# Low part of each head's output is subtracted on VectorE in place of GpSimd

## The chip, the cores and the metric

The program runs on the 8 cores of one Trainium2 chip. Each core handles one image of the batch, and the cores exchange nothing. The metric is the device time in microseconds (us) of the slowest core; the median of three runs is 516.34 us, the lowest 515.42 us.

Each core has five engines that run side by side and wait for each other by semaphores: PE (TensorE, matrix products into PSUM), ACT (ScalarE), DVE (VectorE), POOL (GpSimd) and SP, which here issues most DMAs. Each works through its own list of instructions strictly in order.

## What is computed

Two attention layers in a row on an image of 512 channels x 1024 positions, 8 heads of 64 channels, all in float32. Per layer:

```
xn = group_norm(x, 32 groups)
q, k, v = 1x1 convolutions of xn, split into 8 heads of 64 channels
w = softmax(q^T k / sqrt(64))          # 1024 x 1024 per head
a = w v                                # 64 x 1024 per head
out = x + proj(a) + bias
```

## The kernel before

**Numbers in parts.** Matrix products run on operands that are rounded to a shorter format. To keep float32 accuracy, an operand is split into a high part (the rounded value) and a low part (the value minus its high part), and a product is summed over three pairs of parts. The splitting is the main work of ACT, DVE and POOL.

**Tiling.** A layer has 64 blocks, g = 0 to 63: eight heads of eight query tiles of 128 rows. For block g:

- PE makes 128 x 1024 scores (`scores`, L963) in one of two pairs of PSUM banks. `scores(g)` waits until ACT has read block g-2 (`s_exp`).
- DVE takes the negative row maximum (`row_max`, L744).
- ACT takes the exponential with the row sum (`exp`, L527), into `probs` in SBUF.
- DVE inverts the row sum (`row_inverse`, L750).
- POOL scales the row (`normalise`, L389), then splits its first 256 columns (`split_pair`, L401 and L404), which DMAs then transpose.
- PE transposes the other 768 columns three blocks later (`transpose(g-3)`, L980) in two banks of three 128 x 128 tiles. Each bank must first be free: bank b waits for `s_plow`, the end of DVE's read of that bank in the block before.
- ACT rounds each bank into `probs_t` (`probs_high`, L538), and DVE subtracts it for the low part (`probs_low`, L756, two instructions per block).

**Head outputs.** Every fourth block a half head is finished (index k, 16 per layer, 64 channels x 512 positions). PE sums the products with v in `ps_pv` (L999 to L1020). ACT copies one half (`copy_out`, L549), DVE adds the other (`out_sum`, L775) into the SBUF tensor `head_out`, ACT rounds that into the high part in `va` (`out_high`, L558), and POOL subtracts it for the low part in `va` (`split_out`, L423), which releases `s_o`. `out_sum(k+1)` waits for `s_o` of k, as `head_out` is a single buffer. The projection on PE (`project_out`, L1059) waits for `s_o` too.

**Other work in the loop.** PE projects q and k of the next head (L903). ACT and DVE round and split these (L493, L764) and the next weights: at g = 12, 20, 28, 36, 44 of each layer and at 52 of the first a q/k weight (L678 and L680, 256 columns each), at g = 24, 32, 40, 48 an output weight (L682, 512 columns).

**Order.** It is written out by hand. In block g, DVE does `probs_low(g-3)`, `row_inverse(g-1)`, `row_max(g)`, then the weight if one is due; POOL does `normalise(g-1)`, `split_pair(g-1)`, then `split_out` if one is due. `SPLIT_OUT_AT` sets its blocks: 12, 16, 20, ... 60 for k = 0 to 12, then 64 and 66; the last (k = 15) comes behind the loop.

**End of a layer.** After the loop DVE does `out_sum(15)` and then `add_residual(0)`, `add_residual(1)`, ... (L782), each on a finished projection tile. PE, after three short pieces of projection, goes on to `project_out(5, ...)`, which waits for `s_y` of `add_residual(0)`.

Of the kernel before, what the change touches and what calls it, by code (L numbers as in the profile page):

```python
# [5 lines left out]
F32 = mybir.dt.float32  # L6
# [3 lines left out]
ALU = mybir.AluOpType  # L10
# [11 lines left out]
HEADS, CH = 8, 64  # L22
# [3 lines left out]
G = HEADS * QT  # L26
LAG = 3
HALF = 512
# [55 lines left out]
def attention_blocks(nc, x, weights, small, consts, out):  # L84
    ctx = ExitStack()
    with ctx:
# [251 lines left out]
        @block.gpsimd  # L338
        def _(pool):
            def gn_rstd(m, ct):  # L340

                if m == 0 and ct == 0:
                    pool.wait_ge(s_half, 1)
                pool.wait_ge(s_gvar, CT * m + ct + 1)
                nc.gpsimd.tensor_tensor(g_rstd[:, ct:ct + 1], g_var[:, ct:ct + 1], minus_half[:, :],
                                        ALU.pow).then_inc(s_rstd, 1)

            def gn_apply(m, ct, *parts):

                pool.wait_ge(s_coef, CT * m + ct + 1)  # L350
                if ct >= LAG:
                    pool.wait_ge(s_xlow, parts_done(m, ct - LAG, 1))
                if m:
                    pool.wait_ge(s_trans, 2 * G * m)
                    pool.wait_ge(s_ptwo, G * m)
                for part in parts or (0, 1):
                    cols = part_cols(part)
                    nc.gpsimd.tensor_scalar(x_norm[:, ct % LAG, cols], xin[:, ct, cols], g_scale[:, ct:ct + 1],
                                            g_shift[:, ct:ct + 1], ALU.mult, ALU.add).then_inc(s_applied, 1)

            def weight_low(n, i):

                pool.wait_ge(s_whigh, units_done(n, i))
                parts = unit_parts(i)
                nc.gpsimd.tensor_tensor(parts[:, 1, :], raw[:, i % RAW, :], parts[:, 0, :].bitcast(F32),
                                        ALU.subtract).then_inc(s_wlow, 1)

            gn_rstd(0, 0)
            gn_apply(0, 0)
            pool.wait_ge(s_wlow, 1)  # L370
            weight_low(-1, FIRST_V)
            gn_rstd(0, 1)
            gn_apply(0, 1, 0)
            weight_low(-1, FIRST_V + 1)
            gn_apply(0, 1, 1)
            gn_rstd(0, 2)
            gn_apply(0, 2)
            gn_rstd(0, 3)
            gn_apply(0, 3, 0)
            weight_low(-1, FIRST_V + 2)  # L380
            gn_apply(0, 3, 1)
            weight_low(-1, FIRST_V + 3)

            for n in range(N):
                def normalise(g):

                    s = g % LAG
                    pool.wait_ge(s_inv, G * n + g + 1)
                    nc.gpsimd.tensor_scalar(probs[:, s, :], probs[:, s, :], row_inv[:, g % 4:g % 4 + 1], PROB_SCALE,  # L389
                                            ALU.mult, ALU.mult).then_inc(s_norm, 1)  # L390

                def split_pair(g):

                    s, before = g % LAG, G * n + g - LAG
                    pool.wait_ge(s_norm, G * n + g + 1)
                    if before >= 0:

                        pool.wait_ge(s_pair[before % 4], 16 * (before // 4 + 1))  # L400
                    nc.gpsimd.tensor_scalar(pair[:, s, 0, :], probs[:, s, 0:CD], 1.0, 1.0, ALU.mult,  # L401
                                            ALU.mult).then_inc(s_pone, 1)
                    pool.wait_ge(s_pone, G * n + g + 1)
                    nc.gpsimd.tensor_tensor(pair[:, s, 1, :], probs[:, s, 0:CD], pair[:, s, 0, :],  # L404
                                            ALU.subtract).then_inc(s_ptwo, 1)

                def v_last(t):

                    pool.wait_ge(s_vtwo, KD * n + t + 1)
                    nc.gpsimd.tensor_tensor(v_third[:, :, t, :], v_rest[:, t, :].rearrange("p (h c) -> p h c", h=HEADS),  # L410
                                            v_two[:, :, t, CH:P], ALU.subtract).then_inc(s_vthird, 1)

                def split_out(k, before, count):

                    h = k // 2
                    r = slice(CH * (h % 2), CH * (h % 2) + CH)
                    cols = slice(HALF * (k % 2), HALF * (k % 2) + HALF)
                    pool.wait_ge(before, count)  # L420

                    pool.wait_ge(s_ohigh, NG * n + k + 1)
                    nc.gpsimd.tensor_tensor(a_view[r, h // 2, 1, cols], head_out[r, :],  # L423
                                            a_view[r, h // 2, 0, cols].bitcast(F32), ALU.subtract).then_inc(s_o, 1)
                    pool.wait_ge(s_o, NG * n + k + 1)

                for t in range(KD):
                    v_last(t)
                for g in range(G + LAG):
                    if 1 <= g <= G:  # L430
                        normalise(g - 1)
                        split_pair(g - 1)
                    if g in SPLIT_OUT_AT:
                        split_out(SPLIT_OUT_AT[g], s_ptwo, G * n + min(g, G))
                split_out(NG - 1, s_ptwo, G * n + G)
                if n < N - 1:

                    pool.wait_ge(s_wlow, units_done(n, FIRST_NEXT))
                    for ct in range(CT - 1):
                        weight_low(n, FIRST_V + ct)  # L440
                    for ct in range(CT):
                        if ct == CT - 1:
                            weight_low(n, FIRST_V + CT - 1)
                        gn_rstd(n + 1, ct)
                        gn_apply(n + 1, ct)
# [156 lines left out]
        def _(dve):  # L602
# [120 lines left out]
            for n in range(N):  # L723
# [43 lines left out]
                def out_sum(k):  # L767
# [4 lines left out]
                    if NG * n + k:  # L772
# [2 lines left out]
                    nc.vector.scalar_tensor_tensor(head_out[r, :], ps_pv[0:CH, :], 1.0 / PROB_SCALE, head_half[:, :],  # L775
                                                   ALU.mult, ALU.add).then_inc(s_osum, 1)

                def add_residual(j):

                    o = OUT_TILES[j][0]  # L780
                    dve.wait_ge(s_proj, NP * n + j + 1)
                    nc.vector.scalar_tensor_tensor(out_tile(j), out_bank(j), par[:, n, P_BIAS + o:P_BIAS + o + 1],  # L782
                                                   out_tile(j), ALU.add, ALU.add).then_inc(s_y, 1)
# [10 lines left out]
                for g in range(G + LAG):  # L794
# [8 lines left out]
                        row_inverse(g - 1)  # L803
                    if g < G:
                        row_max(g)
                    if g in SPLIT_AT and (n < N - 1 or SPLIT_AT[g] < FIRST_NEXT):
                        weight_low(n, SPLIT_AT[g])
                    if g == PARTIAL_AT:

                        dve.wait_ge(s_partial, n + 1)  # L810
                        nc.vector.tensor_tensor(out_tile(0), ps_qk[:, :], out_tile(0), ALU.add).then_inc(s_joined, 1)
                out_sum(NG - 1)
                for j in range(3):
                    add_residual(j)
                if n == N - 1:
# [418 lines left out]
```

## Time and profile before

| | before |
|---|---|
| median of the runs | 516.34 us |
| the profiled execution | 517.34 us |
| its span, first to last instruction (slowest core) | 515.0 us |
| PE busy in the span | 501.3 us (97%) |
| DVE busy | 405.1 us (79%) |
| POOL busy | 361.4 us (70%) |
| ACT busy | 366.8 us (71%) |

The profile lists, for each instruction, its start, its duration, its engine and line, and what ended the idle time ahead of it. The span of 515.0 us is part of the execution's 517.34 us; 2.3 us lie around it. PE's busy time is modelled, so a high share alone does not say that PE is at its limit; what matters is whether it waits. A wait of another engine costs time only if PE is late because of it.

### The profile page before, as it was taken

What the parts mean: (1) busy time and instruction counts of PE and PEld (TensorE: products, weight loads), DVE (VectorE), ACT (ScalarE), POOL (GpSimd) and SP (SyncE); (2) the same over time, 40 slices, a digit from 0 to 9 for tenths busy, and PEclk for the clock granted to TensorE, in tenths of its full rate; (3) what the DMA queues carried; (4) which work ended last, traced back from release to release, by engine and by line L of the source; (5) the groups of instructions that cost most, each with busy time, mean ns of one, the idle gap of its engine ahead of it and who ended that gap; (6) DMA issues with size and microseconds to landing.
All of it is one profiled execution on the core that took longest, in us unless ns stands there. A gap on an engine that the chain in (4) does not pass through costs nothing.

```text
span 515.0 us, 8676 instructions; the slowest of 8 cores (510.9 to 515.0 us)
## 1 busy us (share of the span) xinstructions
PE 501.3 (97%) x2689; PEld 380.9 (74%) x2689; DVE 405.1 (79%) x743; ACT 366.8 (71%) x705; POOL 361.4 (70%) x456
## 2 busy tenths in 40 slices
PE   7999899999999999999999999999999999999997
PEld 3688677777777777767777876777777777776775
DVE  3764889898999898985596378989898989988733
ACT  2364868888888888876244577888888888887730
POOL 1560878888888888888164167888879888888830
PEclk9799999999999999999999999999999999999999
DMA  7225565657576565622020546555575655552204
GB/s 225 93 60 127 102 131 113 134 114 135 133 139 138 128 130 124 133 42 49 4 62 21 123 112 124 112 124 104 128 135 133 135 105 122 113 112 45 42 20 163
DMA packets 91291, 55.25 MB, mean 107 GB/s; under 512 B 73072, under 2 KB 73200, under 8 KB 91248
## 3 DMA queue, kind: packets, MB, share of 16 engines
q1 hardware_dynamic: 90816, 54.29, 48.2%
q10 hardware_dynamic: 432, 0.42, 0.3%
q8 instruction: 22, 0.36, 0.3%
q14 instruction: 21, 0.17, 0.1%
HBM read 10.65 MB, written 2.10 MB: 25 GB/s over the span
## 4 chain that ended last, share of the span: by engine, by line
PE 85%; DVE 8%; ACT 2%; issue 1%; DMA 1%; POOL 1%; SPq 0%; POOLq 0%; ACTq 0%
PE ps_s L963 20%; PE ps_t L980 15%; PE ps_qk L903 13%; PE ps_pv L1020 9%; PE ps_s L1059 5%; PE ps_pv L999 5%; PE ps_s L914 4%; PE ps_s L939 4%; PE ps_pv L1010 3%; PE ps_pv L1005 3%; DVE neg_max L744 3%; PE ps_qk L1059 2%; DMA xin<-x 1%; ACT probs L527 1%; PE ps_t L939 1%
## 5 line engine op out<-in xcount | busy, mean ns | idle before, releaser
L389 POOL TENSOR_SCALAR probs<-probs,row_inv 128x1024 f32<-128x1024 f32 x128 | 143.8, 1123 | 62.9 <-DVE row_inv L750 56.6
L744 DVE TENSOR_REDUCE neg_max<-ps_s 128x1 f32<-128x1024 f32 x128 | 154.1, 1204 | 0.0
L527 ACT ACTIVATE probs<-ps_s,neg_max 128x1024 f32<-128x1024 f32 x128 | 143.4, 1120 | 10.1 <-DVE neg_max L744 7.3
L963 PE MATMUL ps_s<-k_lh,q_parts 128*128 128x512 f32 x512 | 149.0, 412 | 0.6 <-ACT probs L527 0.5
L756 DVE TENSOR_TENSOR probs_t_low<-ps_t,probs_t 128x384 f16<-128x384 f32 x256 | 129.5, 546 | 4.0 <-ACT probs_t L538 3.6
L538 ACT ACTIVATE probs_t<-ps_t 128x384 fp32r<-128x384 f32 x256 | 111.6, 489 | 25.8 <-PE ps_t L980 24.7
L980 PEld LDWEIGHTS ps_t<-cst,probs 128*128 128x128 f32 x768 | 90.1, 140 | 28.0 <-issue 6.0
L980 PE MATMUL ps_t<-cst,probs 128*128 128x128 f32 x768 | 106.0, 274 | 4.5 <-DVE probs_t_low L756 3.8
L963 PEld LDWEIGHTS ps_s<-k_lh,q_parts 128*128 128x128 f32 x512 | 86.9, 189 | 12.5 <-ACT probs L527 1.3
L404 POOL TENSOR_TENSOR pair<-probs,pair 128x256 f16<-128x256 f32 x128 | 87.0, 680 | 10.7
L903 PE MATMUL ps_qk<-xn,wqk 128*128 128x512 f32 x336 | 86.1, 391 | 0.0
L903 PEld LDWEIGHTS ps_qk<-xn,wqk 128*128 128x128 f32 x336 | 63.1, 188 | 14.4
L401 POOL TENSOR_SCALAR pair<-probs 128x256 f16<-128x256 f32 x128 | 54.4, 425 | 14.2 <-DMA pair_t<-pair 3.3
L423 POOL TENSOR_TENSOR va<-head_out,va 64x512 fp32r<-64x512 f32 x32 | 41.0, 1281 | 19.5 <-ACT va L558 17.3
L750 DVE RECIPROCAL row_inv<-row_sum 128x1 f32<-128x1 f32 x128 | 20.8, 162 | 40.3 <-ACT probs L527 40.0
L1020 PE MATMUL ps_pv<-probs_t,va 128*128 128x512 f32 x192 | 50.0, 395 | 0.0
L549 ACT ACTIVATE head_half<-ps_pv,par 64x512 f32<-64x512 f32 x32 | 21.9, 685 | 29.4 <-PE ps_pv L1020 29.4
L1020 PEld LDWEIGHTS ps_pv<-probs_t,va 128*128 128x128 f32 x192 | 36.1, 188 | 8.5
L1059 PE MATMUL ps_s<-va,wvp 128*128 128x512 f32 x150 | 37.8, 398 | 0.5 <-DVE xin L782 0.5
L775 DVE SCALAR_TENSOR_TENSOR head_out<-ps_pv,head_half 64x512 f32<-64x512 f32 x32 | 21.7, 680 | 19.7 <-ACT head_half L549 11.5
L493 ACT ACTIVATE qk_part<-ps_qk,qk_shift 128x512 fp32r<-128x512 f32 x30 | 20.7, 688 | 19.9 <-PE ps_qk L903 16.6
L1059 PEld LDWEIGHTS ps_s<-va,wvp 128*128 128x128 f32 x150 | 27.3, 188 | 6.9 <-DVE xin L782 1.3
(75 smaller groups left out, 515.9 us busy)
## 6 DMA issues: line engine op xcount, KB each, us to landing
k_lh<-qk_part SPq DMA_DIRECT2D x64, 128.0 KB, 2.3
q_parts<-qk_part SPq DMA_DIRECT2D x32, 256.0 KB, 3.1
q_parts<-qk_part SPq DMA_DIRECT2D x64, 128.0 KB, 3.2
raw<-weights SPq DMA_DIRECT2D x31, 256.0 KB, 3.3
pair_t<-pair SPq DMA_TRANSPOSE x128, 2.5
out<-xin SPq DMA_DIRECT2D x8, 256.0 KB, 2.3
xin<-x SPq DMA_DIRECT2D x3, 512.0 KB, 10.6
xin<-x SPq DMA_DIRECT2D x2, 256.0 KB, 6.8
```

Source lines behind the costliest of these rows:

```text
L389: nc.gpsimd.tensor_scalar(probs[:, s, :], probs[:, s, :], row_inv[:, g % 4:g % 4 + 1], PROB_SCALE, ALU.mult, ALU.mult).then_inc(s_norm, 1)
L401: nc.gpsimd.tensor_scalar(pair[:, s, 0, :], probs[:, s, 0:CD], 1.0, 1.0, ALU.mult, ALU.mult).then_inc(s_pone, 1)
L404: nc.gpsimd.tensor_tensor(pair[:, s, 1, :], probs[:, s, 0:CD], pair[:, s, 0, :], ALU.subtract).then_inc(s_ptwo, 1)
L527: nc.scalar.activation(probs[:, g % LAG, :].rearrange("p (b n) -> p b n", b=2), ps_s[:, b:b + 2, :], ACT.Exp, bias=neg_max[:, g % 4:g % 4 ...
L538: nc.scalar.activation(probs_t[:, g // 4 % 2, KB * b:KB * b + KB, q:q + P], ps_t[:, b, 0:P * KB].rearrange("p (k q) -> p k q", k=KB), ACT. ...
L744: nc.vector.reduce_max(neg_max[:, g % 4:g % 4 + 1], ps_s[:, b:b + 2, :], AX.XY, negate=True).then_inc(s_max, 1)
L756: nc.vector.tensor_tensor(probs_t_low[:, g // 4 % 2, KB * b:KB * b + KB, q:q + P], ps_t[:, b, 0:P * KB].rearrange("p (k q) -> p k q", k=KB ...
L903: last = nc.tensor.matmul(ps_qk[:, :], wqk[:, h % 2, w, P * (j % CT):P * (j % CT) + P], xn[:, v, j % CT, HALF * k:HALF * k + HALF], start= ...
L963: last = nc.tensor.matmul(ps_s[:, b + k, :], q_parts[:, w, s, P * qt:P * qt + P], k_lh[:, s, HALF * k:HALF * k + HALF], start=w == 0, stop ...
L980: last = nc.tensor.transpose(ps_t[:, b, P * k:P * k + P], probs[:, g % LAG, P * c:P * c + P], ident)
L1020: last = nc.tensor.matmul(ps_pv[:, :], v_view[:, h, kt, :], probs_t[:, k % 2, kt, :], start=False, stop=kt == KP - 1)
L1059: mm = nc.tensor.matmul(bank, wvp[:, o, w, P * ct:P * ct + P], a_view[:, ct, v, HALF * k:HALF * k + HALF], start=i in firsts, stop=i in lasts)
```

## The change

`split_out` moves from POOL's list to DVE's. On POOL the instruction with its two waits disappears; on DVE the same subtraction stands behind `row_max(g)` of the same block and ahead of the weight, and the last one (k = 15) stands between `out_sum(15)` and `add_residual(0)`. It keeps its wait for ACT's `out_high` (`s_ohigh`) and its signal `s_o`. Nothing else changes.

```
-                def split_out(k, before, count):
-                    h = k // 2
-                    r = slice(CH * (h % 2), CH * (h % 2) + CH)
-                    cols = slice(HALF * (k % 2), HALF * (k % 2) + HALF)
-                    pool.wait_ge(before, count)
-                    pool.wait_ge(s_ohigh, NG * n + k + 1)
-                    nc.gpsimd.tensor_tensor(a_view[r, h // 2, 1, cols], head_out[r, :],
-                                            a_view[r, h // 2, 0, cols].bitcast(F32), ALU.subtract).then_inc(s_o, 1)
-                    pool.wait_ge(s_o, NG * n + k + 1)
...
-                    if g in SPLIT_OUT_AT:
-                        split_out(SPLIT_OUT_AT[g], s_ptwo, G * n + min(g, G))
-                split_out(NG - 1, s_ptwo, G * n + G)
...
+                def split_out(k):
+                    h = k // 2
+                    r = slice(CH * (h % 2), CH * (h % 2) + CH)
+                    cols = slice(HALF * (k % 2), HALF * (k % 2) + HALF)
+                    dve.wait_ge(s_ohigh, NG * n + k + 1)
+                    nc.vector.tensor_tensor(a_view[r, h // 2, 1, cols], head_out[r, :],
+                                            a_view[r, h // 2, 0, cols].bitcast(F32), ALU.subtract).then_inc(s_o, 1)
...
                     if g < G:
                         row_max(g)
+                    if g in SPLIT_OUT_AT:
+                        split_out(SPLIT_OUT_AT[g])
                     if g in SPLIT_AT and (n < N - 1 or SPLIT_AT[g] < FIRST_NEXT):
                         weight_low(n, SPLIT_AT[g])
...
                 out_sum(NG - 1)
+                split_out(NG - 1)
                 for j in range(3):
                     add_residual(j)
```

DVE's list before, from the row maximum of a block with a q/k weight to that of the next block:

```order
L744 TENSOR_REDUCE neg_max<-ps_s 128x1
L678 SCALAR_TENSOR_TENSOR wqk<-raw,wqk 128x4x64
L680 TENSOR_TENSOR wqk<-raw,wqk 128x4x64
L756 TENSOR_TENSOR probs_t_low<-ps_t,probs_t 128x3x128 x2
L750 RECIPROCAL row_inv<-row_sum 128x1
L744 TENSOR_REDUCE neg_max<-ps_s 128x1
```

The same place in the changed kernel, where lines stand some 17 higher up:

```order
L727 TENSOR_REDUCE neg_max<-ps_s 128x1
L768 TENSOR_TENSOR va<-head_out,va 64x512
L661 SCALAR_TENSOR_TENSOR wqk<-raw,wqk 128x4x64
L663 TENSOR_TENSOR wqk<-raw,wqk 128x4x64
L739 TENSOR_TENSOR probs_t_low<-ps_t,probs_t 128x3x128 x2
L733 RECIPROCAL row_inv<-row_sum 128x1
L727 TENSOR_REDUCE neg_max<-ps_s 128x1
```

The subtraction into `va` now stands ahead of the two weight instructions and of the two `probs_low`.

POOL's list at that place before, where L389, L401 and L404 belong to one block each time:

```order
L389 TENSOR_SCALAR probs<-probs,row_inv 128x1024
L401 TENSOR_SCALAR pair<-probs 128x256
L404 TENSOR_TENSOR pair<-probs,pair 128x256
L423 TENSOR_TENSOR va<-head_out,va 64x512
L389 TENSOR_SCALAR probs<-probs,row_inv 128x1024
```

In the changed kernel L423 is gone from POOL, and the next block's L389 follows L404 directly.

## Rows read from the trace of the kernel before

**Rows 1.** The page: span, and busy time of each engine (share, instructions).

```profile
span 515.0 us, 8676 instructions; the slowest of 8 cores (510.9 to 515.0 us)
PE 501.3 (97%) x2689; PEld 380.9 (74%) x2689; DVE 405.1 (79%) x743; ACT 366.8 (71%) x705; POOL 361.4 (70%) x456
```

**Rows 2.** Busy time by windows: twelve of four blocks each, 75.81 to 221.85 us.

```profile
sum 146.04, PE 145.92 PEld 112.30 DVE 131.38 ACT 124.91 POOL 121.84; mean PE 12.16 PEld 9.36 DVE 10.95 ACT 10.41 POOL 10.15
```

**Rows 3.** Groups by line: busy us, mean ns, idle time before, releaser.

```profile
L423 POOL TENSOR_TENSOR va<-head_out,va 64x512 fp32r<-64x512 f32 x32 | 41.0, 1281 | 19.5 <-ACT va L558 17.3
```

**Rows 4.** Timeline (start us, us, engine, line), first layer's g = 12, q/k weight.

```profile
82.77 1.20 DVE L744 TENSOR_REDUCE neg_max<-ps_s 128x1 f32<-128x1024 f32 x1
82.95 1.12 POOL L389 TENSOR_SCALAR probs<-probs,row_inv 128x1024 f32<-128x1024 f32 x1 [0.24 <-DVE row_inv L750]
...
83.89 0.45 DVE L678 SCALAR_TENSOR_TENSOR wqk<-raw,wqk 128x256 fp32r<-128x256 f32 x1
84.16 0.45 POOL L401 TENSOR_SCALAR pair<-probs 128x256 f16<-128x256 f32 x1
84.27 0.61 DVE L680 TENSOR_TENSOR wqk<-raw,wqk 128x256 fp32r<-128x256 f32 x1
84.69 0.72 POOL L404 TENSOR_TENSOR pair<-probs,pair 128x256 f16<-128x256 f32 x1
84.80 1.01 DVE L756 TENSOR_TENSOR probs_t_low<-ps_t,probs_t 128x384 f16<-128x384 f32 x2
...
86.25 0.82 PE L980 MATMUL ps_t<-cst,probs 128*128 128x128 f32 x6
86.82 1.17 PE L963 MATMUL ps_s<-k_lh,q_parts 128*128 128x512 f32 x4
```

**Rows 5.** Timeline, DVE and PE, second layer's g = 44, the last q/k weight.

```profile
429.76 1.01 DVE L756 TENSOR_TENSOR probs_t_low<-ps_t,probs_t 128x384 f16<-128x384 f32 x2
...
431.21 0.81 PE L980 MATMUL ps_t<-cst,probs 128*128 128x128 f32 x6
```

**Rows 6.** Timeline, first layer's g = 24, output weight; then second layer's g = 48.

```profile
120.69 0.71 DVE L682 TENSOR_TENSOR wvp<-raw,wvp 128x512 fp32r<-128x512 f32 x1
120.95 0.71 POOL L401 TENSOR_SCALAR pair<-probs 128x256 f16<-128x256 f32 x1
121.33 1.01 DVE L756 TENSOR_TENSOR probs_t_low<-ps_t,probs_t 128x384 f16<-128x384 f32 x2
...
122.77 0.81 PE L980 MATMUL ps_t<-cst,probs 128*128 128x128 f32 x6
...
441.68 1.01 DVE L756 TENSOR_TENSOR probs_t_low<-ps_t,probs_t 128x384 f16<-128x384 f32 x2
...
443.39 0.82 PE L980 MATMUL ps_t<-cst,probs 128*128 128x128 f32 x6
```

**Rows 7.** Timeline, first layer's g = 4: the one weight ahead of all `split_out`.

```profile
61.26 1.01 DVE L756 TENSOR_TENSOR probs_t_low<-ps_t,probs_t 128x384 f16<-128x384 f32 x2
...
61.95 0.92 PE L980 MATMUL ps_t<-cst,probs 128*128 128x128 f32 x6 [0.23 <-DVE probs_t_low L756]
```

**Rows 8.** Timeline, first layer's g = 60, no weight.

```profile
229.96 1.01 DVE L756 TENSOR_TENSOR probs_t_low<-ps_t,probs_t 128x384 f16<-128x384 f32 x2
...
231.18 0.82 PE L980 MATMUL ps_t<-cst,probs 128*128 128x128 f32 x6
```

**Rows 9.** Timeline, end of the first layer: the last half head, first residual, projection 5.

```profile
252.83 0.69 DVE L775 SCALAR_TENSOR_TENSOR head_out<-ps_pv,head_half 64x512 f32<-64x512 f32 x1 [4.76 <-ACT head_half L549]
...
253.55 0.75 DVE L782 SCALAR_TENSOR_TENSOR xin<-ps_s,par,xin 128x512 f32<-128x512 f32 x1
253.55 0.63 ACT L558 ACTIVATE va<-head_out 64x512 fp32r<-64x512 f32 x1 [0.75 <-DVE head_out L775]
...
254.35 5.74 PE L1059 MATMUL ps_s<-va,wvp 128*128 128x512 f32 x24 [0.22 <-DVE xin L782]
```

**Rows 10.** Waits: who waited for whom, us in total, times, longest.

```profile
DVE head_out L775 <- POOL va L423: 7.8, 2, 3.9
```

## The prediction

> **What bounds the kernel now.** I read the page first: PE is busy for 97% of the span, DVE for 79%, POOL for 70% [rows 1]. As PE's busy share is modelled, I then cut the loop into windows of four blocks, the rhythm in which a half head is finished. In twelve such windows PE is busy 145.92 of 146.04 us, and a window takes 12.17 us every time; DVE is busy 10.95 of it on average and POOL 10.15 [rows 2]. So in the loop PE sets the pace, nobody makes it wait, and relief for POOL has nothing to shorten there. What has to be found out is whether DVE, with 1.2 us to spare per window, can take one more instruction without making PE late. The timeline answers that, since PE waits for DVE at one place in every block: it can overwrite a bank of transposes only when `probs_low` has read it.
>
> **The change part by part.**
>
> *Taken from POOL*: 32 instructions of 1.28 us, 41.0 us [rows 3], and their waits. In the loop this gives nothing, as PE waits for no one. Elsewhere the only large wait for this instruction is DVE's `out_sum` of half head 14 in each layer, 7.8 us in two waits [rows 10]. There DVE has no earlier work, and `out_sum` must wait for ACT's copy anyway. I count 0, and for the bound at most these 7.8 us.
>
> *Added to DVE*: the subtraction on 64 x 512, both inputs in SBUF. The nearest row is L682, same operation, same 512 columns, same place behind `row_max`: 0.71 us [rows 6]. But what counts is how far `probs_low` moves, and there the rows show something. L401 on POOL takes 0.45 us at g = 12 and 0.71 us at g = 24, for the same work: at g = 24 it starts at 120.95 while DVE's L682 runs until 121.40, and it ends 0.26 us behind that [rows 6]. At g = 12 DVE's L678 ends at 84.34, which is POOL's L389 end (84.07) plus 0.27; L401 ends at 84.61, another 0.27 later; L680, started at 84.27 behind L401, ends at 84.88, again 0.27 later; L404 ends 0.53 behind that [rows 4]. These instructions, each with SBUF inputs only (DVE's with two), run one at a time, 0.27 us per 256 columns, in the order in which they start. The DVE instructions that read PSUM do not take part.
>
> The Trainium skill has this rule in SBUF — State Buffer, section "Who interferes with whom": a VectorE instruction with two SBUF inputs contends with a GpSimd instruction that reads SBUF, the pair of ports is an exclusive lock, and issue order decides who blocks. Hanging on that page: by it the sum is the 10.2 us worked out below, without such waiting it would be 5.1 us. The rows above agree with it, L401's 0.71 against 0.45 us.
>
> So at a block with a q/k weight I lay out the new order by the rows at g = 12 [rows 4]. L389 ends at 84.07. `split_out` stands where L678 stood and takes 0.53 (512 columns), to 84.60. L401 has waited since 84.16 and goes next, to 84.87. L678 follows to 85.14. L404 starts 0.08 behind L401's end (as 84.69 behind 84.61), at 84.95; L680 starts 0.07 ahead of L678's end (as 84.27 ahead of 84.34), at 85.07. L404 is first, by 0.12 (L401 was first by 0.11 in the row), and takes 0.53, to 85.67; L680 ends at 85.94 instead of 84.88. **`probs_low` moves by 1.06 us**, not by 0.63.
>
> At a block with an output weight the chain is `split_out` 0.53, L401 0.27, L682 0.53, where L682 alone was 0.53: **0.80 us**. At a block without a weight it is 0.53 and the 0.10 from the end of `row_max` (83.97) to that of L389: **0.63 us**.
>
> *What PE loses.* PE starts a bank 0.14 us after the `probs_low` that frees it: L756's first half ends at about 61.81 (half of its two instructions, 0.55), PE starts at 61.95 [rows 7]. The second bank starts half of 0.57 us behind the first (86.25 to 86.82 for six transposes), so at g = 12 PE wants it at 86.54; `probs_low` ends at 85.81, plus 0.14 is 85.95; **slack 0.58** [rows 4]. The same subtraction at the 11 q/k places gives 0.41 to 0.79, from 0.58 at the first to 0.59 at the last [rows 5], 5.81 together. Each slack is below 1.06, so PE loses 11 x 1.06 - 5.81 = **5.85 us**. At the 8 output places it is 0.57 at the first and 0.85 at the last [rows 6]; four lie below 0.80 (0.57, 0.69, 0.69, 0.70), which costs **0.55 us**. Without a weight, g = 60 has 0.36 [rows 8] and g = 56 0.34, against 0.63: about 0.29 x 4 = **1.16 us** over both layers. At g = 16, where DVE waits for ACT ahead of this pair, the slack is above 0.63: nothing.
>
> Does DVE catch up before the next `split_out`? By the rows the delay shrinks at every place where DVE was ahead of ACT or PE, and 1.2 us of spare time per window stand against 0.63 to 1.06 added, of which PE's own loss absorbs half. I take it that it does; if not, see the third rival.
>
> *End of a layer.* `add_residual(0)` starts at 253.55, right behind `out_sum(15)`; PE's projection 5 waits for it and starts at 254.35 [rows 9]. Now `split_out(15)` stands between. It needs ACT's `out_high`, 253.55 to 254.18, and then about 0.64, so `add_residual(0)` starts near 254.85 and PE near 255.65: **1.3 us**, in both layers 2.6 us. Behind the waiting instruction on DVE stand all other residuals and the next layer's statistics; PE is busy behind them, so nothing wins it back. Bounds: 1.2 (subtraction 0.55) to 1.45 us. At the last `split_out`, s_o itself comes sooner than before, but PE needs it only after projection 5.
>
> *Sum*: 5.85 + 0.55 + 1.16 + 2.6 = 10.2 us. The profiled execution took 517.34 us, of which 515.0 are the span; the median is 1.0 below it. The sum gives 527.5 for that execution and **526.5** against the median of 516.34, 2.0% more.
>
> **The rivals.**
>
> 1. *The second handover goes the other way*: L680 gets in ahead of L404 (the lead is only 0.12 us). Then `probs_low` moves by 0.53 at q/k blocks, only the five places with 0.41 to 0.43 pay, 0.55 us in all; with 0.55, 1.16 and 2.6 that is 4.9: 521.2. The case of no waiting at all (0.63 everywhere: 1.28 + 0.06 + 1.16 + 2.6 = 5.1) ends at the same time, 521.4. Against it: every start order in rows 4 and 6 was kept.
> 2. *All of it fits in the loop's slack*, and only the layer ends cost: 2.6 us, 518.9. For it: DVE's 1.2 us per window. Against it: slack at the bank, not spare time, decides, and 1.06 exceeds each of the 11.
> 3. *DVE becomes the bound* (clearly slower): it doesn't resynchronise within a window, and every move reaches PE in full: 11 x 1.06 + 8 x 0.80 + 6 x 0.63 + 2.6 = 24.4 us: 540.7. It decides once what is added exceeds the spare 1.2 us of a window. Against it: 1.06 is below that, if narrowly.
> 4. *Faster*: POOL's relief reaches the path, at most the 7.8 us of rows 10 less the 2.6 of the layer ends: 511.1. Against it: PE is not waiting for POOL there. The Trainium skill leans to this side (GPSIMD Engine Reference, section 4.1, Engine selection): an elementwise operation with two inputs belongs on VectorE, GpSimd being about twice as slow. The trace agrees on the price, 1.28 against 0.71 us; 32 x 0.57 is 18.2 us of engine time saved, but none of it is PE's.
>
> **How the numbers follow.** Forecast 0.60, first rival 0.19, second 0.10, third 0.07, fourth 0.04. The forecast's own range is 523.5 to 529.5 (0.2 us either way in the slack of each of the 11 q/k places is 2.2 us, and 0.8 for the rest). The range of 519.0 to 531.0 takes in the first rival and leaves out most of the others, 0.2. 2% is about what a measurement of this kernel tells from no change; it lies at 526.7. Of the forecast a little under half lies above it, 0.29, and the third rival adds 0.07: slower 0.36. Faster than 506.0 takes more than the fourth rival's 511.1: 0.02. The rest, 0.62, is within 2%.
>
> **What would show it.** In the changed profile: `split_out` on DVE at about 0.7 us behind `row_max`; L401 stretched to about 0.7 us there, L404 and the second weight instruction to about 0.8 us; the transposes of the block after next idle ahead of them by 0.3 to 0.65 us, released by `probs_low`, at 11 places; windows of four blocks at 12.17 or 12.8 us in turn; PE at the layer end waiting some 1.5 us for the first residual (0.22 before and 1.3 more). A time near 521 with L680 ahead of L404 would be the first rival; windows all longer than 12.9 us the third. Wrong in kind would be a PE that waits nowhere in the loop, or a POOL whose freed time moves PE forward.

## The result, and the profile after

The changed kernel took 522.26 us in the median of four runs (522.07 to 524.38). The ratio to the kernel before is 1.013, with a 95% interval of 1.0109 to 1.0151. On the 516.34 us of before that is 6.7 us more (5.6 to 7.8), within 2%; the two medians lie 5.9 us apart. In some executions the cores of a die show a lower granted clock and take longer, and these are left out of every median, ratio and mean here. The profiled execution took 524.38 us, 522.3 of them the span, where the kernel before had 517.34 and 515.0. In the changed kernel `row_max` is L727, `probs_low` L739, `split_out` L768, the q/k weight L661 and L663, the output weight L665, `copy_out` L532, `out_sum` L758, `out_high` L541, `add_residual` L775, the transposes L976, `scores` L959 and `project_out` L1055; POOL's lines have kept their numbers.

The page, in answer to [rows 1]:

```profile
span 522.3 us, 8617 instructions; the slowest of 8 cores (517.4 to 522.3 us)
PE 503.5 (96%) x2689; PEld 379.9 (73%) x2689; DVE 424.0 (81%) x775; ACT 369.3 (71%) x705; POOL 330.7 (63%) x424
```

POOL is busy 30.7 us less, DVE 18.9 more, and PE's share has fallen by a point. Where PE loses is seen in the windows of four blocks, in answer to [rows 2]. I cut them where PE is at the same point of its list as in the windows before, so that a window's length is what the four blocks took:

```profile
75.33:87.50 12.17, 12.17 (x71) 9.41 (x71) 11.16 (x21) 10.44 (x22) 9.06 (x12) 1.00 0.53 109
...
99.67:112.54 12.87, 12.43 (x72) 9.32 (x71) 11.82 (x21) 10.90 (x22) 8.77 (x12) 1.00 0.48 103
112.54:124.87 12.33, 12.33 (x72) 9.29 (x71) 11.47 (x21) 10.61 (x21) 8.65 (x12) 1.00 0.74 120
...
sum 148.77, PE 147.14 PEld 111.79 DVE 138.45 ACT 126.08 POOL 111.60; mean PE 12.26 PEld 9.32 DVE 11.54 ACT 10.51 POOL 9.30
```

The twelve windows take 148.77 us where they took 146.04. The first holds g = 12, a block with a q/k weight, and loses nothing: 12.17 us. The third holds g = 20, also with a q/k weight, and takes 12.87. The fourth, with the output weight of g = 24, takes 12.33. Behind them the windows are 12.17 us again until the next odd head's place: the delay doesn't run on. The clock granted to TensorE is 1.00 in all of them, the 2.4 GHz level, so none of it is the clock.

The groups by line, in answer to [rows 3] (busy us, mean ns, idle time before, releaser):

```profile
L976 PE MATMUL ps_t<-cst,probs 128*128 128x128 f32 x768 | 107.2, 275 | 7.0 <-DVE probs_t_low L739 6.4 <-POOL probs L389 0.5
L401 POOL TENSOR_SCALAR pair<-probs 128x256 f16<-128x256 f32 x128 | 61.9, 483 | 14.7 <-DMA pair_t<-pair 3.8
L1055 PE MATMUL ps_s<-va,wvp 128*128 128x512 f32 x150 | 37.7, 398 | 3.2 <-DVE xin L775 3.2
L768 DVE TENSOR_TENSOR va<-head_out,va 64x512 fp32r<-64x512 f32 x32 | 22.3, 698 | 1.8 <-ACT va L541 1.4
```

The subtraction takes 0.70 us on DVE, 22.3 us where POOL needed 41.0. PE now waits 6.4 us for `probs_low` at the transposes (before: 3.8) and 3.2 us for the residual at the two layer ends (before: 0.5); the mean of L401 has gone from 425 to 483 ns. So POOL, rid of 41.0 us of work, is busy only 30.7 us less: L401 alone shows 7.5 us more.

Now g = 12 of the first layer, in answer to [rows 4] (timeline: start us, us, engine, line):

```profile
82.30 1.21 DVE L727 TENSOR_REDUCE neg_max<-ps_s 128x1 f32<-128x1024 f32 x1
...
83.42 0.71 DVE L768 TENSOR_TENSOR va<-head_out,va 64x512 fp32r<-64x512 f32 x1
83.69 1.05 POOL L401 TENSOR_SCALAR pair<-probs 128x256 f16<-128x256 f32 x1
84.06 0.41 DVE L661 SCALAR_TENSOR_TENSOR wqk<-raw,wqk 128x256 fp32r<-128x256 f32 x1
...
84.40 0.61 DVE L663 TENSOR_TENSOR wqk<-raw,wqk 128x256 fp32r<-128x256 f32 x1
84.82 0.72 POOL L404 TENSOR_TENSOR pair<-probs,pair 128x256 f16<-128x256 f32 x1
84.93 1.00 DVE L739 TENSOR_TENSOR probs_t_low<-ps_t,probs_t 128x384 f16<-128x384 f32 x2
85.76 0.82 PE L976 MATMUL ps_t<-cst,probs 128*128 128x128 f32 x6
```

L401 starts at 83.69, 0.37 us ahead of L661, and yet L661 goes first: it ends at 84.47, and L401, stretched to 1.05 us, ends 0.27 behind it, at 84.74. `probs_low` starts 2.63 us behind the start of `row_max`; before it was 2.03 [rows 4]. So it moves by 0.60, about what the estimated slack of 0.58 allows, and PE loses nothing there: its six transposes take 0.82 us without idle time, as before. At g = 20, two windows on, the same list runs in another order:

```profile
106.84 1.20 DVE L727 TENSOR_REDUCE neg_max<-ps_s 128x1 f32<-128x1024 f32 x1
...
108.07 0.69 DVE L768 TENSOR_TENSOR va<-head_out,va 64x512 fp32r<-64x512 f32 x1
108.24 0.79 POOL L401 TENSOR_SCALAR pair<-probs 128x256 f16<-128x256 f32 x1
...
108.79 0.51 DVE L661 SCALAR_TENSOR_TENSOR wqk<-raw,wqk 128x256 fp32r<-128x256 f32 x1
109.11 0.73 POOL L404 TENSOR_TENSOR pair<-probs,pair 128x256 f16<-128x256 f32 x1
109.22 0.90 DVE L663 TENSOR_TENSOR wqk<-raw,wqk 128x256 fp32r<-128x256 f32 x1
110.04 1.01 DVE L739 TENSOR_TENSOR probs_t_low<-ps_t,probs_t 128x384 f16<-128x384 f32 x2
...
110.73 0.92 PE L976 MATMUL ps_t<-cst,probs 128*128 128x128 f32 x6 [0.44 <-DVE probs_t_low L739]
```

Here L401 goes first (it ends at 109.03): L661 starts only 0.03 behind the end of L768 and ends 0.27 behind L401, and L404 gets in ahead of L663. `probs_low` starts 3.20 us behind `row_max`, where it started 2.03 behind before at this place too: moved by 1.17. PE stands idle for 0.44 us and then starts its second bank late as well.

What differs is the half of the tensors on which the subtraction runs. Heads lie in `va` two by two: an even head (k = 0, 1, 4, 5, ...) on partitions 0 to 63, an odd one (k = 2, 3, 6, 7, ...) on 64 to 127. g = 12, 28 and 44 of both layers are even heads' places; g = 20, 36 and 52 of the first layer and 20 and 36 of the second are odd heads'.

**Where the time comes from.** Of each block I took the start of `scores` after and before on the same core (the slowest, the same one in both traces) and let the difference run from g = 0; a loss is a step in it. It begins at -0.5: the loop starts that much earlier in this execution, a shift that differs by core and run. Up to g = 21 it stays near -0.5; the scores of g = 22 start at 111.41 (before 111.17), a step of 0.70. In the first and second layer together, in us:

| place | forecast | steps measured |
|---|---|---|
| q/k weight, odd head, 5 places | 3.2 | 5 x 0.70 = 3.5 |
| q/k weight, even head, 6 places | 2.65 | 0 |
| output weight, odd head, 4 places | 0.55 | 4 x 0.16 = 0.6 |
| output weight, even head, 4 places | 0 | 0 |
| g = 56 and 60 | 1.16 | 1.0 |
| two layer ends | 2.6 | 1.2 + 1.2 = 2.4 |
| sum | 10.2 | 7.5 |

(The first two rows are the forecast's 5.85 taken apart: the slacks of the five odd places add up to 2.09, so 5 x 1.06 - 2.09; the other six to 3.72.) The span has grown by 7.3, and as it starts from -0.5 the whole rise is 7.7; 0.2 of it lie in no step of the table. On six of the eight cores the second layer's g = 36 costs only 0.1, because L401 comes late there, behind a DMA: with four steps of 0.70 the sum is 6.9, beside the 6.7 by the ratio.

The layer end, in answer to [rows 9] (timeline):

```profile
255.98 0.63 ACT L541 ACTIVATE va<-head_out 64x512 fp32r<-64x512 f32 x1 [0.75 <-DVE head_out L758]
256.64 0.69 DVE L768 TENSOR_TENSOR va<-head_out,va 64x512 fp32r<-64x512 f32 x1 [0.70 <-ACT va L541]
257.36 0.75 DVE L775 SCALAR_TENSOR_TENSOR xin<-ps_s,par,xin 128x512 f32<-128x512 f32 x1
...
258.17 3.92 PE L1055 MATMUL ps_s<-va,wvp 128*128 128x512 f32 x16 [1.62 <-DVE xin L775]
```

DVE stands idle for 0.70 us until ACT's `out_high` is done, subtracts, and only then does the residual for which PE waits: 1.62 us instead of 0.22. In answer to [rows 10], of the waits (us in total, times, longest):

```profile
DVE head_out L758 <- ACT head_half L532: 15.8, 8, 4.0
```

The 7.8 us of waiting for POOL's `s_o` are gone, but `out_sum` now waits 15.8 us for ACT's copy where it waited 11.5, and no step shows a gain of PE from it.

### The profile page after: what moved, and what is told of

It is laid out like the page before. It is cut to its first block, busy times and chain, and to the rows that moved or that the text cites. A ratio compares the mean times of both kernels' runs of the same rounds, so it can differ in the third digit from the quotient of the medians.

```text
span 522.3 us, 8617 instructions; the slowest of 8 cores (517.4 to 522.3 us)
## 1 busy us (share of the span) xinstructions
PE 503.5 (96%) x2689; PEld 379.9 (73%) x2689; DVE 424.0 (81%) x775; ACT 369.3 (71%) x705; POOL 330.7 (63%) x424
## 4 chain that ended last, share of the span: by engine, by line
PE 74%; DVE 13%; ACT 8%; issue 2%; POOL 1%; DMA 1%; SPq 0%; POOLq 0%; ACTq 0%
PE ps_s L959 17%; PE ps_t L976 14%; PE ps_qk L899 10%; PE ps_pv L1016 8%; PE ps_s L1055 5%; PE ps_s L910 4%; PE ps_s L935 4%; DVE neg_max L727 4%; ACT probs L510 4%; PE ps_pv L995 4%; PE ps_pv L1006 3%; PE ps_pv L1001 2%; ACT probs_t L521 2%; DVE probs_t_low L739 2%; DMA xin<-x 1%
## 5 line engine op out<-in xcount | busy, mean ns | idle before, releaser
L389 POOL TENSOR_SCALAR probs<-probs,row_inv 128x1024 f32<-128x1024 f32 x128 | 144.3, 1127 | 93.6 <-DVE row_inv L733 93.1
L727 DVE TENSOR_REDUCE neg_max<-ps_s 128x1 f32<-128x1024 f32 x128 | 154.0, 1203 | 0.0
L959 PE MATMUL ps_s<-k_lh,q_parts 128*128 128x512 f32 x512 | 149.1, 413 | 0.6 <-ACT probs L510 0.5
L739 DVE TENSOR_TENSOR probs_t_low<-ps_t,probs_t 128x384 f16<-128x384 f32 x256 | 129.3, 544 | 3.9 <-ACT probs_t L521 3.4
L976 PEld LDWEIGHTS ps_t<-cst,probs 128*128 128x128 f32 x768 | 89.1, 140 | 34.2 <-issue 14.3
L976 PE MATMUL ps_t<-cst,probs 128*128 128x128 f32 x768 | 107.2, 275 | 7.0 <-DVE probs_t_low L739 6.4
L959 PEld LDWEIGHTS ps_s<-k_lh,q_parts 128*128 128x128 f32 x512 | 86.9, 189 | 12.7 <-ACT probs L510 1.4
L404 POOL TENSOR_TENSOR pair<-probs,pair 128x256 f16<-128x256 f32 x128 | 89.2, 697 | 10.7
L401 POOL TENSOR_SCALAR pair<-probs 128x256 f16<-128x256 f32 x128 | 61.9, 483 | 14.7 <-DMA pair_t<-pair 3.8
L532 ACT ACTIVATE head_half<-ps_pv,par 64x512 f32<-64x512 f32 x32 | 22.0, 686 | 29.8 <-PE ps_pv L1016 29.8
L1055 PE MATMUL ps_s<-va,wvp 128*128 128x512 f32 x150 | 37.7, 398 | 3.2 <-DVE xin L775 3.2
L758 DVE SCALAR_TENSOR_TENSOR head_out<-ps_pv,head_half 64x512 f32<-64x512 f32 x32 | 21.7, 679 | 16.2 <-ACT head_half L532 15.8
L1055 PEld LDWEIGHTS ps_s<-va,wvp 128*128 128x128 f32 x150 | 27.3, 188 | 9.8 <-DVE xin L775 4.1
L935 PE MATMUL ps_s<-wvp,xn 128*128 128x512 f32 x96 | 28.4, 421 | 0.0
```

The source lines that it names most:

```text
L727: nc.vector.reduce_max(neg_max[:, g % 4:g % 4 + 1], ps_s[:, b:b + 2, :], AX.XY, negate=True).then_inc(s_max, 1)
L739: nc.vector.tensor_tensor(probs_t_low[:, g // 4 % 2, KB * b:KB * b + KB, q:q + P], ps_t[:, b, 0:P * KB].rearrange("p (k q) -> p k q", k=KB ...
L959: last = nc.tensor.matmul(ps_s[:, b + k, :], q_parts[:, w, s, P * qt:P * qt + P], k_lh[:, s, HALF * k:HALF * k + HALF], start=w == 0, stop ...
L976: last = nc.tensor.transpose(ps_t[:, b, P * k:P * k + P], probs[:, g % LAG, P * c:P * c + P], ident)
L1055: mm = nc.tensor.matmul(bank, wvp[:, o, w, P * ct:P * ct + P], a_view[:, ct, v, HALF * k:HALF * k + HALF], start=i in firsts, stop=i in lasts)
```

## The experiments

Each kernel is the changed kernel with the edit shown, unless it says otherwise. "Steps" are those of the table, on one core against the trace of before; "mean span" is the mean of the eight cores' spans over a kernel's runs.

**Which parts cost.** The last subtraction of a layer goes back to POOL:

```
+ (POOL, behind its loop)   split_out(NG - 1, s_ptwo, G * n + G)
- (DVE)                     split_out(NG - 1)
```

> The changed kernel, but the last half head of each layer (k = 15) is subtracted on GpSimd as before; the other 30 stay on VectorE. Theory (two costs: PE waits in the loop, and the first residual late at each layer end): the layer ends come back to the time of before, PE's wait for the first residual falls from 3.2 to about 0.5 us over both layers, and the time is some 2.4 us below the changed kernel, about 4.5 to 5 us above before. Rival (VectorE's load alone costs, 32 instructions alike): 1/32 of the loss per instruction, so two fewer give back 0.4 us.

Measured: 521.12 us, ratio 1.0102 (1.0076 to 1.0127), 5.3 us. The steps in the loop stay (0.67 to 0.71 at four of the odd q/k places; the fifth, the second layer's g = 36, goes by core from 0.1 to 0.8; 4.5 us in all on the core read), and the step of 1.2 us at a layer end has become a gain of 0.2. The waits:

```profile
PE ps_t L986 <- DVE probs_t_low L750: 6.4, 15, 0.9
...
PE ps_s L1065 <- DVE xin L786: 0.5, 2, 0.2
```

The wait at the residual is back at 0.5 us, that at the transposes is the changed kernel's. The layer-end term is the forecast's mechanism, and separate from the loop. The 0.2 gives back most of the step at g = 60 (0.24 here).

Then the even heads alone on DVE (odd ones and the last on POOL), and the odd heads and the last alone (even ones on POOL):

```
e2 (DVE)  + if g in SPLIT_OUT_AT and SPLIT_OUT_AT[g] // 2 % 2 == 0:   split_out(...)
   (POOL) + if g in SPLIT_OUT_AT and SPLIT_OUT_AT[g] // 2 % 2 != 0:   split_out(...)
e3 (DVE)  + if g in SPLIT_OUT_AT and SPLIT_OUT_AT[g] // 2 % 2 == 1:   split_out(...)
   (POOL) + if g in SPLIT_OUT_AT and SPLIT_OUT_AT[g] // 2 % 2 != 1:   split_out(...)
```

> Only the half heads of heads 0, 2, 4, 6 (partitions 0 to 63) are subtracted on VectorE, the others and the last on GpSimd. Theory (in the lower partitions the weight instruction behind it starts before the subtraction ends, so no GpSimd instruction comes between the two and PE is not late; only g = 60 pays): about 0.2 us per layer, 0.5 us above before in all, no wait of PE for VectorE at g = 14, 30, 46. Rival of the prediction (each q/k place moves by 1.06 us): 6 places of 0.5 us and g = 60, some 3.5 us above before.

> The complement: only the half heads of heads 1, 3, 5, 7 (partitions 64 to 127, the last of the layer among them) on VectorE. Theory (a weight instruction on partitions 0 to 127 behind a subtraction on 64 to 127 starts only when that has ended, so the waiting GpSimd instruction goes between): PE loses 0.7 us at each of g = 20, 36 of both layers and 52 of the first, 0.15 us at g = 24, 40, 0.3 us at g = 56, and 1.2 us at each layer end: 3.5 + 0.6 + 0.6 + 2.4 = 7.1, nearly the whole loss. Rival (the loss is spread over all 32 alike): half the loss, 3.4 us.

Measured: even heads alone 515.66 us, ratio 0.9999 (0.9988 to 1.0011); odd heads and the last 524.40 us, ratio 1.0167 (1.0145 to 1.0188). With the even heads alone there is one step per layer, 0.23 at g = 60, which the layer end gives back (0.2). With the odd heads every step of the table but that one is there, in its size: 0.67 to 0.69, 0.13 to 0.15, and 1.3 to 1.4 at the layer ends. So half of the moved instructions are free, and the other half carry the loss. By the steps the odd heads alone cost 7.2 us, about as much as the whole change; by the ratio 8.6. I ran both again, side by side:

> The changed kernel as it is, on the same chip as the run behind it. Theory: 7.2 us above before (3.5 at the odd q/k places, 0.6 at the odd output places, about 1 at the ends of the loops, 2.4 at the layer ends).

> Only odd heads on VectorE, again, beside the changed kernel. Theory (even heads cost nothing but 0.2 us at g = 60): 0 to 0.5 us below the changed kernel. Rival (mixing the two engines costs by itself): above the changed kernel by 1.5 us or more, as the first look (8.6 against 6.7) would have it.

Measured: the changed kernel 523.21 us, ratio 1.0126 (1.0111 to 1.0142); the odd heads 523.92, ratio 1.0148 (1.0128 to 1.0168). The intervals overlap, but the mean spans differ, 519.3 us and 519.9. The traces show where. At the second layer's g = 28, where POOL still does the subtraction of an even head, PE waits for POOL's `normalise` on five of the eight cores in both runs of the odd heads, by 0.2 to 0.7 us; in the kernel before and in the changed kernel no core does. On core 6 of the second run (lines some 12 higher than in the changed kernel, `split_out` L419):

```profile
383.87 0.41 POOL L401 TENSOR_SCALAR pair<-probs 128x256 f16<-128x256 f32 x1 [2.16 <-DMA pair_t<-pair]
...
385.12 1.29 POOL L419 TENSOR_TENSOR va<-head_out,va 64x512 fp32r<-64x512 f32 x1
...
387.68 0.87 PE L988 MATMUL ps_t<-cst,probs 128*128 128x128 f32 x6 [0.69 <-POOL probs L389]
```

L401 comes late behind a DMA, and the 1.29 us of `split_out` behind it then reach PE through `normalise`. In the changed kernel L401 waits there too (1.32 us on core 0), but no `split_out` stands behind it on POOL, and PE is not late. Besides, the second layer's g = 36 costs 0.7 us on seven and six of the eight cores, where in the changed kernel it did on two and three. So mixing the two engines does cost something of its own, some 0.7 us by the mean spans.

**What makes an odd q/k place dear.** POOL's L401 waits until the weight is done:

```
  (POOL, behind normalise(g - 1))
+ if g in SPLIT_AT and g in SPLIT_OUT_AT and (n < N - 1 or SPLIT_AT[g] < FIRST_NEXT):
+     pool.wait_ge(s_wlow, units_done(n, SPLIT_AT[g]))
```

> The changed kernel, but in the blocks that have both a subtraction and a weight GpSimd's pair split waits until VectorE has done the weight. So no GpSimd instruction stands between the subtraction and the weight. Theory (GpSimd's turns between VectorE's instructions make probs_low late by 1.17 us at the odd q/k places): it is then late by 0.65 to 0.75 us, PE loses about 0.3 instead of 0.7 us at each of the five, 2 us less than the changed kernel. Rival (VectorE's added duration alone makes PE late): no change.

Measured: 519.96 us, ratio 1.0068 (1.0047 to 1.0090), 3.5 us. The odd q/k steps are 0.11 to 0.13 instead of 0.70, the layer ends stay at 1.2. At g = 20 (lines two higher than in the changed kernel):

```profile
106.80 0.43 DVE L663 SCALAR_TENSOR_TENSOR wqk<-raw,wqk 128x256 fp32r<-128x256 f32 x1
107.14 0.42 DVE L665 TENSOR_TENSOR wqk<-raw,wqk 128x256 fp32r<-128x256 f32 x1
107.48 1.01 DVE L741 TENSOR_TENSOR probs_t_low<-ps_t,probs_t 128x384 f16<-128x384 f32 x2
107.65 0.40 POOL L401 TENSOR_SCALAR pair<-probs 128x256 f16<-128x256 f32 x1 [1.51 <-DVE wqk L665]
```

With POOL out of the way the two weight instructions take 0.43 and 0.42 us instead of 0.51 and 0.90, and L401 0.40. Of the 0.70 us at such a place, 0.58 are POOL's turns in between; the DVE instruction's own duration leaves 0.12.

**Why the even places are free.** DVE waits for the end of its own subtraction before it goes on:

```
  def split_out(k): ...
      nc.vector.tensor_tensor(a_view[r, h // 2, 1, cols], ..., ALU.subtract).then_inc(s_o, 1)
+     dve.wait_ge(s_o, NG * n + k + 1)
```

> The changed kernel with one wait more: behind each subtraction VectorE waits until it has ended before it starts the next instruction. Nothing else differs. Theory (what spares the half heads in partitions 0 to 63 is that the weight instruction starts before the subtraction ends, and so ahead of the GpSimd instruction that waits): the six q/k places of even heads (g = 12, 28, 44) now cost like the others, about 0.55 us each by their slack of 0.58, some 3.3 us more than the changed kernel in all; there GpSimd's first pair instruction shrinks from 1.05 to about 0.8 us, as it gets in earlier, and the first weight instruction grows from 0.41 to about 0.5 us. Rival (the partitions themselves matter, not the overlap): no change within 0.5 us.

Measured: 525.07 us, ratio 1.0180 (1.0155 to 1.0204), 9.3 us. Even q/k places now cost 0.44 each where L401 is not late; odd ones are unchanged. At g = 12:

```profile
82.10 0.72 DVE L768 TENSOR_TENSOR va<-head_out,va 64x512 fp32r<-64x512 f32 x1
82.38 0.71 POOL L401 TENSOR_SCALAR pair<-probs 128x256 f16<-128x256 f32 x1
82.86 0.51 DVE L661 SCALAR_TENSOR_TENSOR wqk<-raw,wqk 128x256 fp32r<-128x256 f32 x1
```

```
-     r = slice(CH * (h % 2), CH * (h % 2) + CH)
+     r = slice(0, P if h % 2 else CH)
```

> The changed kernel, but for heads 1, 3, 5, 7 the subtraction runs over all 128 partitions, from partition 0, instead of partitions 64 to 127; same columns, same place. It overwrites the low part of the even heads, so the output leaves that part out. Theory (what lets GpSimd in between is that the subtraction starts on another partition than the weight instruction behind it, which therefore waits for its end): the weight instruction now starts before the subtraction ends, probs_low is 0.6 us late instead of 1.17, and by their slack of 0.42 the five odd q/k places lose about 0.2 instead of 0.7 us, 2.5 us less than the changed kernel. Rival (something else in the blocks of odd heads, such as GpSimd standing otherwise): no change, 0.7 us at each.

Measured: 522.99 us, ratio 1.0121 (1.0100 to 1.0141), by the slowest core about the changed kernel's; the mean span is 517.7 us, 1.5 below the 519.3 of the changed kernel on the same chip. The odd q/k steps are 0.60 instead of 0.70. At g = 20:

```profile
105.70 0.72 DVE L768 TENSOR_TENSOR va<-head_out,va 128x512 fp32r<-128x512 f32 x1
105.96 0.71 POOL L401 TENSOR_SCALAR pair<-probs 128x256 f16<-128x256 f32 x1
106.34 0.61 DVE L661 SCALAR_TENSOR_TENSOR wqk<-raw,wqk 128x256 fp32r<-128x256 f32 x1
```

L661 starts 0.08 ahead of the end of L768, and L401 still goes first. The late start is worth the 0.1, and as much or more at the other odd places (about 0.05 instead of 0.15 at the output weights, 0.05 instead of 0.27 at the second layer's g = 56), which together make up the 1.5 us; it does not set the order, and that explanation fell. Left were the number of partitions, and something in the blocks themselves. Two kernels change the second layer only, so that the first serves for comparison:

```
e9   + r = slice(0, P) if n and h % 2 == 0 else slice(CH * (h % 2), CH * (h % 2) + CH)
e10  + r = slice(0, CH) if n else slice(CH * (h % 2), CH * (h % 2) + CH)
```

> The changed kernel, but in the second layer the even heads' subtraction runs over all 128 partitions instead of the lower 64 (the upper rows are written again by the odd head later, so nothing of the result is left out). So far PE loses 0 at the even heads' q/k places (g = 12 and 28) and 0.70 us at the odd heads' (g = 20 and 36). Theory A: what lets VectorE's next weight instruction ahead of a GpSimd instruction that has waited longer is that the subtraction ahead of it covers only the lower 64 partitions. Then in the second layer GpSimd's pair instruction goes first at g = 12 and 28 and PE loses 0.4 to 0.7 us at each of the two (0.8 to 1.4 us of the time), while in the first layer both stay at 0. Theory B: what decides lies in the blocks themselves (when the exponential, the row inverse and the copies of that half head fall). Then g = 12 and 28 stay at 0 in both layers, and the time is that of the changed kernel. g = 20 and 36 stay at 0.70 by both.

> The changed kernel, but in the second layer the odd heads' subtraction runs on the lower 64 partitions instead of the upper 64 (in that layer the odd heads' low part is left out of the output and the even heads' is overwritten). Theory A (the lower 64 partitions decide): in the second layer VectorE's weight instruction starts ahead of the subtraction's end and goes first at g = 20 and 36, as it does at g = 12, and PE loses at most 0.2 us there instead of 0.70 (about 1.0 us less in all), while the first layer's g = 20, 36 and 52 keep 0.70 each. Theory B (the blocks decide): 0.6 to 0.7 us at all five places. The even heads' places stay at 0 by both.

Measured in a single execution each: 523.59 and 522.74 us, where the kernel before took 515.87 on that chip. Even heads over 128 partitions, second layer, g = 44:

```profile
433.07 0.72 DVE L768 TENSOR_TENSOR va<-head_out,va 128x512 fp32r<-128x512 f32 x1
433.34 0.71 POOL L401 TENSOR_SCALAR pair<-probs 128x256 f16<-128x256 f32 x1
433.71 0.61 DVE L661 SCALAR_TENSOR_TENSOR wqk<-raw,wqk 128x256 fp32r<-128x256 f32 x1
...
435.76 0.92 PE L976 MATMUL ps_t<-cst,probs 128*128 128x128 f32 x6 [0.18 <-DVE probs_t_low L739]
```

Odd heads on the lower 64 partitions, second layer, g = 20:

```profile
359.07 0.71 DVE L768 TENSOR_TENSOR va<-head_out,va 64x512 fp32r<-64x512 f32 x1
359.35 1.05 POOL L401 TENSOR_SCALAR pair<-probs 128x256 f16<-128x256 f32 x1
359.72 0.41 DVE L661 SCALAR_TENSOR_TENSOR wqk<-raw,wqk 128x256 fp32r<-128x256 f32 x1
...
361.27 0.92 PE L976 MATMUL ps_t<-cst,probs 128*128 128x128 f32 x6
```

With the subtraction widened, the even place becomes dear: L401 first, a step of 0.42 to 0.45 at g = 12 and 44 (and at 28, where L401 is in time). With it moved to the lower half, the odd place becomes cheap: L661 first, a step of 0.10 to 0.12 instead of 0.68. In the first layer of both, nothing has changed. So the blocks don't decide it; the subtraction's partitions do. In these kernels L661 overtook only where two conditions held together: a subtraction on the lower 64 partitions (on the upper 64 or all 128: no), and no wait behind it (with one: no). Counted over all eight cores of the changed kernel, where L401 had started more than 0.05 us before the end of L768: L661 first in 35 of 35 cases behind an even head, L401 first in 34 of 34 behind an odd one; in the second layer of the other two kernels, L661 first in 10 of 10 behind an odd head moved down, L401 first in 16 of 16 behind a widened even one. Why the chip does this, and why L665, of 512 columns and another operation, doesn't overtake behind even heads (27 of 27 cases), no run tells.

**A better place.** `split_out` one block sooner, in blocks without a weight; then also the last one behind the first three residuals:

```
- SPLIT_OUT_AT = {g + 1: k for g, k in COPY_AT.items()}
+ SPLIT_OUT_AT = dict(COPY_AT)
  e7 also:
-             split_out(NG - 1)
              for j in range(3):
                  add_residual(j)
+             split_out(NG - 1)
```

> The subtraction stays on VectorE but stands one block earlier, behind the row maximum of the same block as its sum (g = 4k + 11, where no weight is due and probs_low of before has 1.15 us of slack before PE wants the bank). Theory (place and slack decide, not the instruction's cost): PE waits for VectorE nowhere in the steady loop, and only the layer ends remain, about 2.4 us above before. Rival (VectorE's load costs wherever it stands): like the changed kernel, 6 to 7 us above before.

> As the run before it, and the last subtraction of each layer stands behind the first three residuals, so PE's projection 5 no longer waits for it. Theory: the time of before, within 0.5 us either way; s_o of the last half head comes about 0.7 us later than in before (behind three residuals), about when PE asks for it. Faster than before by more than 0.5 us only if GpSimd's relief reaches PE somewhere. Rival (VectorE's load costs wherever it stands): 4 us above before.

Measured: 518.97 us, ratio 1.0056 (1.0039 to 1.0072), and 516.88 us, ratio 1.0003 (0.9991 to 1.0015). One block sooner, no step is left in the loop but 0.2 net at g = 59 to 61, and the layer ends cost 1.2 each: 2.8 us together, beside 2.9 by the ratio. In the second one the layer ends are back at the kernel before's, by the waits:

```profile
PE ps_t L976 <- DVE probs_t_low L739: 3.6, 7, 0.9
...
PE ps_s L1055 <- DVE xin L775: 0.5, 2, 0.2
```

Both figures are about the kernel before's (3.8 and 0.5). With these losses removed, the move of 41.0 us of POOL's work gains nothing that the times show.

## Why the prediction came out high

The measured 522.26 us (523.1 by the ratio) lies below the forecast's own range of 523.5 to 529.5 and inside the stated one of 519.0 to 531.0, which had been stretched to take in the first rival, an order that was not the one found. That it lies inside is in part luck.

- *PE sets the loop's pace, POOL's relief is worth nothing*: held. The last kernel above shows it directly: no losses, POOL busy 330.3 us instead of 361.4, and the time of before. POOL's L389 merely waits longer for DVE's `row_inverse`.
- *What runs one at a time, at 0.27 us per 256 columns*: held in all the rows shown (L401 ends 0.27 behind L661, or L661 0.27 behind L401). The kernel in which L401 waits shows that this is what costs at the odd places: 0.58 of 0.70 us.
- *"In the order in which they start", "L401 has waited since 84.16 and goes next"*: this is the step that failed, and with it the term of 5.85 us, of which 3.5 were measured. It held at the five odd q/k places, where `probs_low` moves by 1.17 (forecast 1.06) and PE loses 0.70 each (0.44 us of it idle ahead of the transposes, within the 0.3 to 0.65 named): 3.5 us for the forecast's 3.2. At the six even places L661 went ahead of an L401 that had started 0.37 us earlier; `probs_low` moves by 0.60, the slack (0.58 or more by the estimate) just about allows it, and 2.65 us of the forecast are not there. Where the subtraction was widened to 128 partitions, `probs_low` moved by 1.08 at g = 44 (435.06 - 431.95 = 3.11, less the 2.03 of before), the forecast's 1.06. The Trainium skill, SBUF — State Buffer, section "Who interferes with whom", makes issue order the rule. The trace agrees at the odd places, 34 of 34, and not at the even ones, 35 of 35 the other way. The first rival had the right doubt, of an order that turns, but at the second handover; it turned at the first, and only at the even places. The delay that it gave them (0.53) is near the measured 0.60, and its time of 521.2 is nearer than the forecast's 526.5, but by luck: at the odd places it had 0.55 us of loss where 3.5 were measured.
- *Output weights*: 0.55 forecast, 0.6 measured. The four places with slack below 0.80 are the odd heads'; there L665 runs behind L401 or, at g = 24, ahead of it.
- *g = 56 and 60*: 1.16 forecast, 1.0 measured, part of which the layer end gives back.
- *Layer ends*: 1.3 each forecast, 1.2 measured; PE's wait is 1.62 us, 1.40 more than before; the step is 0.2 smaller, as the step at g = 60 is given back there. The kernel that undoes it alone shows the term to be independent of the rest.
- *DVE catches up*: held. Windows of 12.17 us follow on the long ones and the steps don't grow, so the third rival fell; the second fell because the loop does lose 5.1 us.
- *The fourth rival*: `out_sum(14)` lost its wait for POOL and waits for ACT's copy instead; no step shows a gain from it. The Trainium skill (GPSIMD Engine Reference, section 4.1, Engine selection) has GpSimd about twice as slow for such an operation. The trace agrees, 0.70 us on DVE against 1.28 on POOL; yet 18.7 us of engine time bought 6.7 us of loss.

With the even places at 0 and the other terms as forecast, the sum would have been 7.5 us; the ratio says 6.7 (5.6 to 7.8).

## What to carry to other kernels

An instruction that is faster on another engine is not thereby cheaper: price it by what it delays behind it, against the slack at the one place where the bounding engine waits, and place it in a block where nothing else is due (one block sooner cost 0.2 us per layer here, a block with a q/k weight up to 0.70 us each time). In these traces DVE instructions with two SBUF inputs and POOL's took turns of 0.27 us per 256 columns; before counting on an order between them, look at each kind of handover in a trace, as start times alone don't decide it. At a serial end of a stage, work that nobody waits for goes behind the instruction that PE waits for.

## What was not expected of the hardware

- Behind a subtraction on partitions 0 to 63, DVE's next instruction of two SBUF inputs (L661, 256 columns) gets ahead of a POOL instruction that had started 0.37 us earlier and shows 1.05 us for it; behind 64 to 127 or 0 to 127 it doesn't. The subtraction itself takes 0.69 to 0.72 us in all three forms.
- Behind a subtraction on partitions 64 to 127 the next DVE instruction, from partition 0, starts 0.03 us after its end; behind one that begins at partition 0 it starts 0.07 to 0.08 ahead of the end. The Trainium skill describes such a hold (VectorE: DVE Perf Modes, section "Two Vector instructions with no wait between them"), and the rows agree. It is worth 0.1 us at an odd q/k place (0.70 against 0.60) and 1.5 us of the mean span (519.3 against 517.7).
